# Splitting the expert weights on GpSimd in operations of a sixth of the columns

## The diff under test

Each copy and each subtraction of `split_up` and `split_down` becomes six operations, on 128 of 768 columns each for w1 and on 192 of 1152 for w2. Only the last of the six raises the semaphore, by 1 as before; the waits and the order of the four (two) groups are the same.

```diff
-                nc.gpsimd.tensor_copy(hi.bitcast(F32R), raw[:, 0:F]).then_inc(u_part, 1)
-                nc.gpsimd.tensor_copy(far.bitcast(F32R), raw[:, F:2 * F]).then_inc(u_part, 1)
+                raw_far = raw[:, F:2 * F]
+                cuts = [slice(k * P, (k + 1) * P) for k in range(KT)]
+                for c in cuts:
+                    ins = nc.gpsimd.tensor_copy(hi[:, c].bitcast(F32R), raw[:, c])
+                ins.then_inc(u_part, 1)
+                for c in cuts:
+                    ins = nc.gpsimd.tensor_copy(far[:, c].bitcast(F32R), raw_far[:, c])
+                ins.then_inc(u_part, 1)
                 pool.wait_ge(u_part, 4 * e + 1)
-                nc.gpsimd.tensor_tensor(lo.bitcast(F32R), raw[:, 0:F], hi, ALU.subtract).then_inc(u_part, 1)
+                for c in cuts:
+                    ins = nc.gpsimd.tensor_tensor(lo[:, c].bitcast(F32R), raw[:, c], hi[:, c], ALU.subtract)
+                ins.then_inc(u_part, 1)
                 pool.wait_ge(u_part, 4 * e + 3)
-                nc.gpsimd.tensor_tensor(far[CB:P].bitcast(F32R), raw[CB:P, F:2 * F], far[CB:P], ALU.subtract).then_inc(u_part, 1)
+                for c in cuts:
+                    ins = nc.gpsimd.tensor_tensor(far[CB:P, c].bitcast(F32R), raw_far[CB:P, c], far[CB:P, c], ALU.subtract)
+                ins.then_inc(u_part, 1)
                 pool.wait_ge(u_part, 4 * e + 4)
...
-                nc.gpsimd.tensor_copy(hi, raw).then_inc(d_part, 1)
+                for k in range(KT):
+                    ins = nc.gpsimd.tensor_copy(hi[:, k], raw[:, k])
+                ins.then_inc(d_part, 1)
                 pool.wait_ge(d_part, 2 * n + 1)
-                nc.gpsimd.tensor_tensor(lo, raw, hi.bitcast(F32), ALU.subtract).then_inc(d_part, 1)
+                for k in range(KT):
+                    ins = nc.gpsimd.tensor_tensor(lo[:, k], raw[:, k], hi[:, k].bitcast(F32), ALU.subtract)
+                ins.then_inc(d_part, 1)
                 pool.wait_ge(d_part, 2 * n + 2)
```

## The computation

```python
def reference(x, ...):
    x = conv_attention(x)                  # q, k, v by 1x1 convolutions, softmax over 384, output + x
    t = to_tokens(x)                       # 2048 tokens of 192 channels
    t = t + feature_attention(layernorm(t))
    z = layernorm(t).reshape(-1, 192)
    gates = softmax(z @ gate_w + gate_b)
    topk_gates, topk_idx = top_k(gates, 2)     # normalised to a sum of 1
    for e in range(8):
        h = gelu(z @ w1[e] + b1[e])        # w1[e]: 192 x 768
        out = out + combine[:, e:e + 1] * (h @ w2[e] + b2[e])   # w2[e]: 768 x 192
    return from_tokens(t + out)
```

## The kernel as it stood

| | |
|---|---|
| time, median of 3 runs | 491.32 us (490.49 to 495.23) |
| profiled execution, its time | 489.78 us |
| profiled execution, its span | 487.9 us |
| PE busy | 394.1 us (81%) |
| DVE busy | 258.0 us (53%) |
| POOL busy | 252.2 us (52%) |
| ACT busy | 207.1 us (42%) |
| chain that ended last, by engine | PE 28%, POOL 23%, DVE 14%, issue 10%, DMA 8%, ACT 3% |

### Its profile

One profiled execution on the slowest core, in us unless ns is written; L12 is line 12 of the kernel. 1 busy time (PEld: TensorE's weight loads), 2 busy tenths in 40 slices (PEclk: granted clock), 3 DMA queues, 4 the chain that ended last, 5 costly groups with the idle time before them and its releaser, 6 DMA issues.

```text
span 487.9 us, 7015 instructions
## 1 busy us (share of the span) xinstructions
PE 394.1 (81%) x2382; PEld 322.6 (66%) x2382; DVE 258.0 (53%) x628; ACT 207.1 (42%) x522; POOL 252.2 (52%) x223
## 2 busy tenths in 40 slices
PE   8967879999999998166430697799999999999904
PEld 5734345597777775144320597699999899999904
DVE  0178887795442587977650346635353535444400
ACT  1024444534332122001000576467677676868504
POOL 0377787534500123600018338888788788888430
PEclk9577999999999999575555699899999999999966
DMA  7898984000300012312118234468686878777346
GB/s 166 234 343 309 316 291 193 0 1 1 97 1 0 22 59 73 97 24 69 30 49 344 72 107 131 136 172 243 174 240 180 229 186 229 209 205 226 54 73 215
DMA packets 35866, 70.75 MB, mean 145 GB/s; under 512 B 10328, under 2 KB 27320, under 8 KB 31864
## 3 DMA queue, kind: packets, MB, share of 16 engines
q0 software_dynamic: 13008, 41.49, 30.2%
q1 hardware_dynamic: 22824, 28.82, 18.7%
HBM read 50.54 MB, written 19.76 MB: 144 GB/s over the span
## 4 chain that ended last, share of the span: by engine, by line
PE 28%; POOL 23%; DVE 14%; issue 10%; DMA 8%; ACT 3%; SPq 0%; POOLq 0%; ACTq 0%; DVEq 0%
POOL acc_dram L702 12%; PE bank L1137 7%; POOL rows_in L691 6%; DMA acc_dram<-y_out,token_rows 4%; POOL u_ring L680 3%; DVE scores_e L913 2%; PE bank L1365 2%; PE bank L1309 2%; PE bank L1280 2%; DMA rows_in<-z_dram,token_rows 2%; DVE in_block L1055 1%; PE bank L1308 1%; PE bank L1289 1%; PE bank L1194 1%; POOL d_all L642 1%
## 5 line engine op out<-in xcount | busy, mean ns | idle before, releaser
L1108 DVE TENSOR_TENSOR h_lo<-h_f,h_hi 128x512 fp32r<-128x512 f32 x69 | 53.5, 777 | 87.9 <-ACT h_f L831 87.9
L1137 PE MATMUL bank<-gz_hi,u_ring 128*128 128x256 f32 x414 | 86.4, 290 | 11.6 <-DVE gz_lo L1090 4.3
L702 POOL DMA_INDIRECT acc_dram<-y_out,token_rows x46 | 77.3, 1681 | 29.9 <-issue 12.5
L1410 PE MATMUL bank<-d_all,h_hi 128*128 x276 | 83.7, 369 | 0.1
L830 ACT ACTIVATE h_hi<-bank,u_ring 128x256 fp32r<-128x256 f32 x138 | 69.5, 503 | 32.9 <-PE bank L1137 32.9
L1137 PEld LDWEIGHTS bank<-gz_hi,u_ring 128*128 128x128 f32 x414 | 70.2, 194 | 16.0 <-issue 8.8
L1137 PE MATMUL bank<-gz_lo,u_ring 128*128 128x256 f32 x276 | 73.6, 285 | 0.0
L831 ACT ACTIVATE h_f<-bank,u_ring 128x256 f32<-128x256 f32 x138 | 70.2, 509 | 0.0
L1411 PE MATMUL bank<-d_all,h_lo 128*128 x276 | 70.0, 253 | 0.0
L691 POOL DMA_INDIRECT rows_in<-z_dram,token_rows x46 | 46.6, 1012 | 16.3 <-issue 13.1
L680 POOL DMA_INDIRECT u_ring<-u_dram,u_rows x23 | 22.3, 971 | 61.2 <-DVE u_rows L1076 50.0
(11 more groups left out here) (195 smaller groups left out, 802.0 us busy)
## 6 DMA issues: line engine op xcount, KB each, us to landing
u_dram<-u_split SPq DMA_DIRECT2D x8, 1155.0 KB, 5.2
w_raw<-in_w_dram SPq DMA_DIRECT2D x8, 768.0 KB, 6.6
w_raw<-in_w_dram POOLq DMA_DIRECT2D x6, 576.0 KB, 4.0
t_tok<-in_x_tok_dram SPq DMA_DIRECT2D x1, 1536.0 KB, 8.6
z_dram<-z_tok SPq DMA_DIRECT2D x8, 192.0 KB, 2.0
acc_dram<-t_tok SPq DMA_DIRECT2D x8, 192.0 KB, 2.0
t_tok<-acc_dram SPq DMA_DIRECT2D x8, 192.0 KB, 4.0
w_raw<-in_w_dram SPq DMA_DIRECT2D x2, 576.0 KB, 7.7
```

The source lines that it names most:

```text
L702: nc.gpsimd.indirect_dma_start(acc_dram, bass.IndirectOffsetOnAxis(ap=token_rows[:, h:h + 1], axis=0), y_out[:, h % 4], None, compute_op=A ...
L1108: nc.vector.tensor_tensor(h_lo[j % 2][:, two], h_f[:, q % 3], h_hi[j % 2][:, two].bitcast(F32), ALU.subtract).then_inc(h_done, 1)
L1137: ins = mm(dst, a, b, start=(k == 0), stop=(k == len(terms) - 1))
L1410: mm(bank[5 + k][:, 0:2 * C], h_hi[j % 2][:, f, tok], row, start=(f == 0), stop=False)
```

## Expected

GpSimd was taken to bound the kernel at the splits before the first normalisation and at the w2 split before the gathers. 491.3 + 9 + 2 - 1.5 gave about 501 us, 8 times in 10 between 489 and 511.

## Timing with the edit

Run time went up by 3.2%.

With the change the kernel takes 506.68 us (median of four runs, 505.07 to 507.11) beside 490.9 us for the kernel before: a ratio of 1.0319 (95% interval 1.0277 to 1.0361), so it is slower by about 3%.

The account below looks back on a forecast made before the run.

Parts of the forecast that it names:

- the mechanism that was named: GpSimd's w1 and first w2 splits: each added operation costs about 0.12 us, so the first layer normalisation finishes later.
- the main term: First layer normalisation: the first var_eps comes about 9 us later, all carried to the end of the kernel.
- 20 us of added operations: Eight w1 blocks and first w2 block on GpSimd: 170 more operations at about 0.12 us each, 20 us.
- 9 us that would vanish in waits for data: GpSimd's splits: 9.6 us in which the copy waits for its data take up about 9 us of added work.
- 2.2 us of slack: Before the first var_eps: it follows only 2.21 us after GpSimd comes free, so that much delay is absorbed.
- The forecast that TensorE stands at the transposes: First normalisation: TensorE takes its steps in order and stands at the transposes of normalised tokens, carrying all 9 us.
- 1.5 us to VectorE in the routing stage: Routing stage: shorter GpSimd operations free VectorE sooner while it reads its scores, giving back 1 or 2 us.
- Two later splits among the gathers: Expert stage, chain of gathers: two later splits add 10 operations each, 2 us together.
- The two small terms of the forecast: Routing and expert stages: 1.5 us given back by VectorE, 2 us lost to two later splits among the gathers.
- The rival: Softmax stage: added operations cost only 0.03 us, seven rounds lose about 1 us each, 484 us; faster by over 1%: 0.13.

## Looking back

### Why the change made the kernel slower, and where the forecast was short

The forecast was 501 us with a range of 489 to 511, slower by over 1% at 0.70. The measured 506.68 us (3.2% slower) lies in the range and on the side that was forecast, by the mechanism that was named, but the main term was sized at 9 us and measured 16.5.

**The main cause.** GpSimd splits eight w1 blocks and one w2 block before it computes the first rstd, and TensorE cannot transpose the normalised tokens without that. Each added GpSimd operation costs 0.139 us on the same data (an undisturbed w1 block went from 5.31 to 8.08 us with 20 more). The first var_eps came at 101.27 us instead of 83.95, TensorE stood for 25.8 us, and the next stage began 16.5 us later. With only the w1 splits cut the kernel took 505.26 us, 2.7% over the kernel before; with only the w2 splits cut it took 492.02 us, 0.4% over. Most of the 3.2% is in the w1 splits. That the queue in front of rstd is what costs was shown by moving the first four rstd ahead of the last one or two w1 blocks, with all operations still in sixths: the kernel took 500.7 us, 1.8% over the kernel before instead of 3.2%. The rest of the loss goes with a memset that also follows the splits and that the next stage needs: in that run it came at 106.02 us, ScalarE waited 11.1 us for it, and the next stage still began 10 us later than before (107.35 instead of 97.40 us). A kernel with this memset moved as well was not run, so that the rest would come back with it is not shown.

**The step that was mis-sized: GpSimd is free about 9 us later than VectorE needs it.** It was worked out as 20 us of added operations, less 9 us that would vanish in waits for data, less 2.2 us of slack. The slack held (it counts from 81.74 us, which is the end of the memset behind the splits; the splits themselves end at 80.21). The rest came out worse:

- 170 added operations at 0.12 us were to be 20 us. The 160 of the w1 blocks cost 22.2 us at 0.139 each, and the first w2 block grew by 1.35 us (4.19 to 5.54): 3.6 us more than forecast. The 0.12 was a fixed cost of 0.18 us, read from two copies, less an overlap of 0.06 us. The overlap was right. The fixed cost was too low, by an estimate from the lengths of whole operations and sixths in an undisturbed block: 0.82 and 0.30 us for a copy, 1.81 and 0.47 us for a subtraction, which leave 0.19 and 0.20 us.
- Waits for data between blocks were to give 9 us back. They fell from 6.9 us (2.05, 0.29, 1.82, 0.79 and 1.97 on the timeline before) to 0.3, so between the blocks they gave all that there was. The wait ahead of the first block, which was booked with them, stayed (2.46 before, 2.02 after): 2.4 us more. That idle time ahead of a load cannot be booked as room in general shows in a run with three operations instead of six: the waits belong to a loop of split, store and load over two buffers, the split is part of it, GpSimd still waited up to 2.26 us between blocks, and var_eps came at 90.77 us.
- That blocks beside the softmax stage take longer was not in the sum. The eight blocks took 67.8 us instead of 49.6, which is 18.2; 22.2 less 6.6 is 15.6, so 2.6 us are left. They fall on the blocks that run beside the softmax stage, where a block takes up to 8.8 us instead of 8.08. That VectorE's operations there cause them is read from this coincidence and is not shown by a run.

3.6, 2.4 and 2.6 make 8.6 us; with the 9 of the forecast that is 17.6, beside the 17.3 by which var_eps came later. 16.5 of them reached the next stage.

**What TensorE's order does.** The forecast that TensorE stands at the transposes held: the longest wait ahead of them is 25.8 us. After it the clock was low. The same six matmuls, those of the last block of the softmax attention, in the kernel after and, in the second fence, in the kernel before (TensorE's timeline; start us, us):

```profile
104.17 4.02 PE L1208 MATMUL bank<-beta_t,v_t 128*32 128x384 f32 x6
```

```profile
89.58 2.12 PE L1194 MATMUL bank<-beta_t,v_t 128*32 128x384 f32 x6
```

Twice the time. The busy times by windows show the granted clock, the mean of the window (the value behind the five engines' busy times), first of the kernel after, then of before:

```profile
102.00:104.00 2.00, 0.87 (x4) 0.71 (x4) 1.27 (x3) 0.00 (x0) 1.92 (x4) 0.50 0.65 256
104.00:109.00 5.00, 5.00 (x14) 1.64 (x13) 3.61 (x14) 1.25 (x3) 3.92 (x7) 0.60 0.00 0
```

```profile
86.00:91.00 5.00, 5.00 (x20) 2.03 (x19) 3.95 (x14) 1.53 (x4) 3.47 (x6) 1.00 0.00 0
```

0.50 is the level of 1.2 GHz, behind a stand of 25.8 us; in the window of 0.60 the clock rises (from 109 us on it is 1.00). Before, TensorE was busy there at 1.00, the level of 2.4 GHz. This costs about 2 us on these matmuls, 4.02 beside 2.12, which the forecast left out; it is part of the 16.5 us.

**What was forecast to come back.** The forecast gave 1.5 us to VectorE in the routing stage; 3.0 were measured at the first gather. Three ranking operations fell from 8.25 to 2.24 us, and half of that is lost again before the gather. The timelines show where: GpSimd's two splits end at 223.29 us instead of 202.86, so VectorE's short operations behind the ranking now run beside them. Those from the sum of the ranking to the end of the first lane selections (203.44 to 215.39 us before, 213.73 to 228.88 after) take 3.2 us more. One of them, before and after:

```profile
208.50 0.17 DVE L1044 CAST code<-code_f 128x16 int32<-128x16 f32 x1
```

```profile
220.02 0.56 DVE L1058 CAST code<-code_f 128x16 int32<-128x16 f32 x1
```

Two later splits among the gathers were put at 2 us; they grew by 2.0 and 1.0 us, and the expert stage lost 3.3 us. The two small terms of the forecast were too small by 1.5 us of gain and 1.3 us of loss, so they nearly cancel, and that is luck.

**The rival.** The forecast's way to a faster kernel was that operations overlap so far that each costs only 0.03 us, and that the softmax stage then gains 1 us in each of seven rounds. The gain is there and larger: in the last of these rounds three scalings fell from 3.99 to 1.22 us, and VectorE reached the first residual add 11.9 us earlier, 1.7 us a round. But an operation costs 0.139 us, so GpSimd came 17.3 us late, and VectorE's lead was spent in its 27.5 us of waiting.

The Trainium skill, page "SBUF — State Buffer", section "Who interferes with whom", says that VectorE and GpSimd take a shared pair of ports as an exclusive lock for a whole instruction, that `tensor_scalar` in its two-port form can contend for it, that a `tensor_tensor` with both inputs in SBUF contends with a GpSimd instruction that reads SBUF, and that on trn2 a `tensor_reduce` never does. The traces agree: the scalings and the ranking shrink with the length of GpSimd's operations, while the reduction of the ranking (128x512, from SBUF) takes 0.69 us both behind the splits in the kernel before (203.90 us) and beside them in the kernel after (214.45 us). The sum just ahead of it, a `tensor_tensor`, takes 0.43 us behind the splits and 0.69 beside sixths of them.

### What to carry to other kernels

Cutting an engine's operations smaller pays the fixed cost on every piece, here 0.139 us on GpSimd, and can shorten what another engine waits beside them, as it did here for VectorE. Look first which of the two engines the next stage waits for at the end, since a lead of 11.9 us on VectorE was worth nothing with GpSimd's result 17.3 us late. Before idle time ahead of a load is booked as room, follow the buffer's loop: if the work that is to grow is part of the loop, part of the wait can move with it, as with the splits in three operations. Leave out the wait ahead of the first block, which no later work can fill. A small result that others need, such as an rstd, does not belong behind a long row of preparation in the same queue: its place alone was worth about 7 us here (1.4% of 491).

### What the runs showed of the hardware

- A GpSimd copy or subtraction has a cost that does not shrink with its columns: cutting a copy of 768 columns in six adds 0.66 us to the step from one row to the next (0.77 to 1.43 us, 0.13 per added operation), cutting a subtraction 0.72 us (1.89 to 2.61, 0.14), though a whole subtraction is more than twice as long as a whole copy (1.81 and 0.82 us). The Trainium skill, page "GPSIMD Engine Reference", section "Instruction dispatch", puts an indirect call of tens of cycles on each instruction, behind a fetch and a table lookup; the 0.139 us measured here hold that and whatever else comes once per operation.
- VectorE's operations of 128x512 took 0.71 to 0.82 us beside GpSimd's sixths and 2.15 to 3.12 us beside whole operations. Their own size is the same in both, and with only the w1 splits cut the first of them took 3.12 us, with only the w2 splits cut 0.71: the time goes with the length of the GpSimd operations that run beside them.
